# A loop over turns that arms a hint of its closing branch at the top of every iteration

**Profile.** One profiled execution on the slowest core, in us unless ns is written; L12 is line 12 of the kernel. 1 busy time (PEld: TensorE's weight loads), 2 busy tenths in 40 slices (PEclk: granted clock), 3 DMA queues, 4 the chain that ended last, 5 costly groups with the idle time before them and its releaser, 6 DMA issues.

```text
span 3805.1 us, 72572 instructions
## 1 busy us (share of the span) xinstructions
PE 3319.7 (87%) x21293; PEld 1989.2 (52%) x21508; DVE 2606.3 (68%) x7331; ACT 1670.3 (44%) x3059; POOL 1268.6 (33%) x2337
## 2 busy tenths in 40 slices
PE   6788898889898998989989899897988979889897
PEld 4454555455554555545555455554555545555454
DVE  4676766757677576775767757777667675677764
ACT  2436344354443543445435444354443444434534
POOL 4224332343223432234322343233422334233333
PEclk8899999999999999999999999999999999999998
DMA  2110100101101011020110201101001010010110
GB/s 58 23 24 21 23 7 21 42 2 24 27 2 43 2 24 26 2 43 2 24 26 3 43 1 24 26 7 38 6 19 27 19 26 12 13 23 20 21 23 4
DMA packets 62097, 78.06 MB, mean 21 GB/s; under 512 B 8264, under 2 KB 55888, under 8 KB 60048
## 3 DMA queue, kind: packets, MB, share of 16 engines
q1 hardware_dynamic: 59760, 71.55, 8.8%
q10 hardware_dynamic: 1920, 1.57, 0.1%
HBM read 9.13 MB, written 4.19 MB: 4 GB/s over the span
## 4 chain that ended last, share of the span: by engine, by line
PE 61%; DVE 21%; issue 8%; POOL 4%; ACT 4%; DMA 1%; ACTq 1%; DVEq 1%; POOLq 0%; SPq 0%
PE bank L739 8%; PE bank L835 7%; PE bank L733 7%; DVE nmax L1401 6%; PE bank L751 6%; PE bank L821 5%; PE bank L619 5%; PE bank L629 5%; PE bank L783 3%; PE bank L577 3%; DVE stats L1156 2%; PE bank L784 2%; DVE work L1342 1%; POOL roots L1058 1%; ACT work L988 1%
## 5 line engine op out<-in xcount | busy, mean ns | idle before, releaser
L1401 DVE TENSOR_REDUCE nmax<-bank 128x1 f32<-128x512 f32 (+3 forms) x1408 | 841.5, 636 | 242.3 <-PE bank L784 228.7
L988 ACT ACTIVATE work<-bank 128x512 f32<-128x512 f32 x1280 | 727.1, 601 | 491.1 <-PE bank L821 363.1
L1124 POOL TENSOR_SCALAR_AFFINE_SELECT work<-work 128x256 f32<-128x256 f32 (+1 forms) x1280 | 468.9, 370 | 1032.5 <-ACT work L988 1018.9
L1089 POOL TENSOR_TENSOR work<-work 128x512 f32<-128x512 f32 x384 | 513.3, 1340 | 673.3 <-DVE work L1342 528.1
L821 PE MATMUL bank<-Qs,Ks 128*128 128x256 bf16 (+3 forms) x1928 | 429.6, 300 | 97.9 <-DVE nmax L1401 85.5
L1342 DVE SCALAR_TENSOR_TENSOR work<-work,bank 128x512 f32<-128x512 f32 x384 | 262.7, 684 | 320.9 <-PE bank L739 302.0
L751 PEld LDWEIGHTS bank<-w,work 128*128 128x128 f32 x3072 | 391.3, 191 | 152.4 <-issue 126.8
L783 PE MATMUL bank<-Ks,Qs 128*128 128x128 bf16 (+2 forms) x1536 | 389.5, 287 | 89.4 <-DVE nmax L1401 62.6
L733 PE MATMUL bank<-xT,w 128*128 128x512 f32 x768 | 414.6, 622 | 17.8 <-ACT work L947 14.8
L944 ACT ACTIVATE work<-bank 128x512 f32<-128x512 f32 x384 | 228.4, 595 | 448.2 <-PE bank L733 447.7
L739 PE MATMUL bank<-xT,w 128*128 128x512 f32 x768 | 405.3, 610 | 22.2 <-DVE work L1342 22.1
(11 more groups left out here) (161 smaller groups left out, 4134.6 us busy)
## 6 DMA issues: line engine op xcount, KB each, us to landing
Qs<-Qs SPq DMA_DIRECT2D x64, 288.0 KB
Qs<-q_part SPq DMA_DIRECT2D x96, 128.0 KB
Ks<-k_part SPq DMA_DIRECT2D x288, 32.0 KB
Kd<-Ks SPq DMA_DIRECT2D x32, 216.0 KB
Qs<-Qs SPq DMA_DIRECT2D x64, 96.0 KB
Xin<-in_x SPq DMA_DIRECT2D x16, 256.0 KB, 5.5
out_x<-X SPq DMA_DIRECT2D x16, 256.0 KB, 2.3
w<-in_w SPq DMA_DIRECT2D x3, 768.0 KB, 6.2
```

The lines of the kernel that those rows point to most:

```text
L988: A(E[s][:, m % RING, :], bank[:, ring_bank(("t", (g, u)), s), :], ACT.Exp, scale=float(HD) ** -0.5).then_inc(e_ready[s].sem, 1)
L1089: G.tensor_tensor(gT[s][:, u % GR, :], upT[s][:, u % 2, :], h1T[s][:, u % 2, :], ALU.mult)\
L1124: G.affine_select(out=v, in_=v, compare_op=ALU.is_ge, fill=0.0, base=0, pattern=pat, channel_multiplier=-1).then_inc(e_masked[s].sem, 1)
L1401: V_.tensor_reduce(nmax[s][:, g % 2, heads[0]:heads[0] + c, t], src, AX_X, ALU.max, negate=True).then_inc(mx_used[s].sem, 1)
```

**Old kernel.**

| | before |
|---|---|
| median of 3 runs | 3811.1 us (3802.32 to 3811.62) |
| the profiled execution | 3806.99 us, span 3805.1 us |
| mean granted TensorE clock | 0.959 |
| PE busy | 3319.7 us (87%), 21293 matmuls |
| DVE busy | 2606.3 us (68%), 7331 instructions |
| ACT busy | 1670.3 us (44%), 3059 instructions |
| POOL busy | 1268.6 us (33%), 2337 instructions |
| chain that ended last | PE 61%, DVE 21%, issue 8%, POOL 4%, ACT 4% |
| instruction queues q8 and q14 | 186 packets, 3.05 MB and 231 packets, 1.89 MB |

**Task.**

```python
x = x + 0.5 * ffn0(layernorm(x))     # top 2 of 8 experts, relu, dense over the experts
x = x + attn0(layernorm(x))          # one head of 128, causal softmax
x = x + 0.5 * ffn0(layernorm(x))
x = x + 0.5 * ffn1(layernorm(x))     # 16 heads of 8 over 4 kv heads, rotary, causal softmax,
                                     # then a mixture: top 2 of 4 experts, silu gate, hidden 384
x = x + linear_attn(layernorm(x))    # x + ((x Wq)(x Wk)^T)(x Wv) P, no softmax
x = x + 0.5 * ffn1(layernorm(x))
```

**Patch.** The loop is opened through the program object instead of through the engine, for the same single engine and with the same bounds, and with one more argument. With that argument the loop's first instruction on each engine, in every iteration, is a hint that names the branch at the loop's end and says that it will be taken. The body, the counter and the branch are otherwise as they were. This holds for all five instruction streams (SyncE, TensorE, ScalarE, GpSimd and VectorE), since all of them walk through this function.

```diff
             turn(0, False)
-            with eng.Fori(1, TURNS - 1) as t:
+            with nc.Fori(1, TURNS - 1, engines=[eng.engine], hint_back_edge=True) as t:
                 if own:
                     own.enter(t, 1)
                 turn(t, False)
```

**Outcome.** Change in run time: -0.18%.

The changed kernel took 3802.2 us at the median of 22 runs (3796.38 to 3810.40), the kernel before 3810.7 us (22 runs). The ratio is 0.9982, 95% interval 0.9976 to 0.9989: 0.18% faster, about 7 us (0.0018 x 3810.7 = 6.9). The ratio is not the quotient of the two medians, which differ by 8.5 us. A second comparison of the two kernels gave 0.9973 (0.9962 to 0.9984). The profiled execution took 3800.84 us, its span is 3799.0 us, 6.1 us under that of before.

What follows compares the result with a forecast made beforehand. It took TensorE and its handovers with VectorE to bound most of a turn, the change acting only at five loop edges: 16.5 us won less 1.8 us at the exit, about 15 us, giving 3796 us, range 3786 to 3812 us.

Steps and rivals of the forecast that it cites:

- the class next to the likeliest: Whole kernel: time within 0.3% of before, chance 0.36; faster by over 0.3% had 0.56, slower by over 0.3% 0.08.
- That the waits at the edge are code fetches and lie on the path: Five taken loop branches: near 4 us of issue each is instruction fetch, paid by all engines together; 19.3 us removable at most.
- 16.5 us from the edges: Five taken closing branches: some 3.3 us an edge come back, since some tenths remain and TensorE's stall is shorter than VectorE's.
- TensorE would be freed along with VectorE: Loop edge: both engines' fetch stalls, 3.34 us on TensorE and 3.91 us on VectorE, shrink, returning some 3.3 us an edge.
- the start of a turn had no slack: Start of next turn: nothing swallows the gain, since VectorE's statistics head a chain through GpSimd to TensorE's transposes.
- 1.8 us for the exit: Loop exit: hint wrong once, code behind may be fetched on the path at one edge's price, 3.6 us; half put in.
- The other side: Loop body: hint lost, edges stay, early fetch disturbs nearby code, 18 us extra, 3829 us; slower by over 0.3% had 0.08.

**Why the prediction was right in its direction and half wrong in its size.**

The forecast was 3796 us, 15 us faster, with faster by over 0.3% as the likeliest outcome; 3802.2 us came, 0.18% faster (ratio 0.9982, 0.9976 to 0.9989), inside the range of 3786 to 3812 us, but in the class next to the likeliest. The forecast was a sum of two terms, 16.5 us won at the loop's closing branch less 1.8 us lost when the loop is left. Both were mis-sized to the same side: at the branch 11.3 to 13.2 us came, behind the loop 6.7 us went.

**The main cause.** The main cause of the small gain is that the hint wins at the taken branches and loses more than half of that again when the loop is left. The hint does what it is for on VectorE: at the five taken branches its wait fell from 3.9 us (5.05 us at the first) to about 0.83 us, and by the start of the last turn the changed kernel was 12.8 us ahead. Then 6.7 us were lost again in the code behind the loop, because the hint also said "taken" in the last iteration, where the branch falls through: from there to the end the trace needs 437.2 us instead of 430.5 us. With the hint taken from a register, so that it is right at the exit too, the same stretch takes 431.9 us and the kernel 3791.4 us, where the kernel before took 3806.1 us (ratio 0.9961, 0.9949 to 0.9974). With the hint saying "not taken" in the first five iterations and "taken" in the last, where it is wrong, the kernel is slower than before, 3813.1 us against 3806.6 us (1.0015, 1.0002 to 1.0027).

**That the waits at the edge are code fetches and lie on the path: right.** The argument was five pieces of the chain with nothing but issue, a turn apart, as many as taken branches. An instruction that only hints at a branch shortened them, so they had to do with what follows a branch. The instruction packets in the traces agree: in the kernel before, one of queue q8 starts at 1506.64 us, 1.1 us after TensorE's second taken branch began, and TensorE stands; where the hint took, one starts at 1498.35 us, 3.1 us before that branch at 1501.45 us, and TensorE goes on after 0.49 us. The Trainium skill, "Runtime: NRT & Kernel Launch", section "Instruction fetch mechanics", says that a taken branch to code outside the engine's small window has to wait for a DMA fetch of the target; the trace agrees, with 3.63 to 4.77 us of issue on VectorE in the kernel before. The same section calls the prefetch purely sequential; with the hint it is not so here, as the 0.83 us show.

**16.5 us from the edges: over-sized.** At the edges 13.2 us came in this trace and 11.3 us in a second one. VectorE did get back the 16.5 us (5.05 - 0.88 at the first edge, about 3.1 at each of the other four), but the path did not get all of it. The step that failed is that TensorE would be freed along with VectorE, and that the start of a turn had no slack. TensorE's hint took at the second, fourth and fifth edge of one trace and at the fifth alone of the other. Where it did not take, TensorE's own wait is now on the chain, and when its warm-up matmuls (of zeros) are done it has no wait left for VectorE's normalized input. The chain at the first edge, and the timeline at the third:

```profile
1039.20 3.02 issue
...
1042.23 1.91 PE bank L592 x4
```

```profile
1975.15 1.06 PE L577 MATMUL bank<-ident,XN 128*128 128x128 f32 x4
```

What an edge costs the path can be read on TensorE, from the start of the last eight matmuls of the old turn to the end of the eight gate matmuls of the new one. In the kernel before, at the second edge, that is 1518.02 - 1505.38 = 12.64 us; in the changed kernel it is 1512.16 - 1501.33 = 10.83 us. The last matmuls of the old turn in the timeline of before and of the changed kernel:

```profile
1505.38 1.16 PE L751 MATMUL bank<-w,work 128*128 128x128 f32 x8 [0.47 <-POOL work L1089]
```

```profile
1501.33 1.16 PE L751 MATMUL bank<-w,work 128*128 128x128 f32 x8 [0.47 <-POOL work L1089]
```

The same at all edges, in us; a star stands where TensorE's hint took:

| hint | edge 1 | 2 | 3 | 4 | 5 | sum |
|---|---|---|---|---|---|---|
| none (before) | 14.53 | 12.64 | 13.92 | 12.66 | 13.92 | 67.7 |
| VectorE alone | 11.52 | 11.70 | 11.66 | 10.55 | 10.39 | 55.8 |
| all but TensorE | 10.10 | 11.34 | 11.61 | 11.54 | 11.60 | 56.2 |
| all (the change) | 11.71 | 10.83* | 11.58 | 10.82* | 9.56* | 54.5 |
| all, second trace | 11.99 | 11.66 | 11.58 | 11.58 | 9.56* | 56.4 |

So the edges gave 11.3 to 13.2 us in all four, with or without the hint on TensorE. The trace with VectorE's hint alone begins its last turn 17.8 us earlier than before, though its edges gave 11.9 us; the rest lies between the edges, and no cause of it is shown beyond the scatter of executions.

Where TensorE's hint took, it did its warm-up matmuls early and stood until the normalized input came. At the second edge of the changed kernel it stood 3.61 us, and then worked the four transposes in 1.12 us and the eight gate matmuls in 1.87 us; in the kernel before these took 0.66 and 1.03 us at the same edge, in the timeline:

```profile
1515.62 0.66 PE L577 MATMUL bank<-ident,XN 128*128 128x128 f32 x4 [1.27 <-DVE XN L1180]
...
1516.99 1.03 PE L613 MATMUL bank<-Wg,xT 128*128 128x8 f32 x8
```

That is 0.46 + 0.84 = 1.3 us back at this edge. The granted clock goes with it. The windows of these instructions, the changed kernel first (stretch in us, its length, busy time and count of PE, PEld, DVE, ACT and POOL, granted clock, DMA share, GB/s):

```profile
1508.50:1511.90 3.40, 3.35 (x16) 2.79 (x16) 3.25 (x6) 0.60 (x1) 0.00 (x0) 0.50 0.30 88
```

```profile
1515.60:1518.00 2.40, 2.12 (x17) 1.69 (x18) 2.40 (x5) 0.60 (x1) 0.00 (x0) 1.00 0.00 0
```

The granted clock was 0.50 (the lower level, 1.2 GHz) in the first and 1.00 (the higher, 2.4 GHz) in the second. The length of the wait alone does not tell which comes. In the kernel before, at the third edge, the same transposes took 1.12 us after a wait of 1.34 us (granted clock 0.50); in the changed kernel, at the fifth edge, they took 0.66 us after 2.81 us (1.00):

```profile
1982.79 1.12 PE L577 MATMUL bank<-ident,XN 128*128 128x128 f32 x4 [1.34 <-DVE XN L1180]
```

```profile
2902.09 0.66 PE L577 MATMUL bank<-ident,XN 128*128 128x128 f32 x4 [2.81 <-DVE XN L1180]
```

So the lower clock takes back part of what a freed TensorE wins at two of its three edges, and that the hint brings the lower clock about is not shown. With the hint on TensorE alone nothing was gained (ratio 1.0000, 0.9992 to 1.0009), and with it on all engines but TensorE the kernel took 3799.8 us beside 3799.2 us with all: what TensorE's hint is worth is too small to be seen. With VectorE's alone it was 3793.0 us against 3806.1 us (0.9973).

**1.8 us for the exit: the term that was mis-sized most in proportion.** It was half the price of one edge, put in for code behind the loop that may have to be fetched on the path. It measured 6.7 us, and nothing of it is at the branch, where VectorE went on after 0.22 us. It comes 20 to 77 us after each engine's own closing branch: VectorE waits 1.74 us at 3382 us, GpSimd 2.5 us at 3390 us, ScalarE 1.9 us at 3433 us, each with a packet of an instruction queue within 0.7 us of the wait's start. Three engines pay at different times, all in a stretch where the chain passes through them, so that the prices add up: 1.73 + 2.40 + 1.42 = 5.6 us on the chain, of the 6.7 us. With the hint on VectorE alone, wrong at the exit there and nowhere else, the stretch cost only 1.1 us more than before.

**The other side, a hint lost over the long body so that the kernel takes 3829 us: did not happen** on VectorE. On TensorE the hint was without effect at two of five edges, at four of five in a second trace, and no more was paid than a wait of the size that was there before.

**What to carry to other kernels.**

A long loop body can pay a code fetch at every taken closing branch, on each engine for itself (here 3.6 to 4.8 us on VectorE and 3.7 to 4.0 us on TensorE); look for pieces of issue of the same length a turn apart, and count them. A hint that always says "taken" is wrong once, and here the bill came behind the loop, once on each of three engines and at three different times: price it as a sum over engines, not as one more edge, and let the hint follow the loop counter if the loop is short. When one of two engines that wait side by side is freed, the other's wait sets the gain. Put hints where the chain passes: here the hint on VectorE alone (ratio 0.9973), or on all engines and right at the exit (0.9961), did at least as well as the change (0.9982 and 0.9973).

**What the runs showed of the hardware that was not expected.**

- TensorE's hint is not reliable from one edge to the next, with the same code at the same place: its closing branch lasted 3.89, 0.49, 3.77, 0.51 and 1.44 us in one trace of the changed kernel and 4.17, 4.07, 3.97, 3.97 and 1.20 us in the other. Where it did not take, TensorE's instruction packet starts 1.1 to 1.2 us after the branch begins, as without a hint; where it took, 1.1 to 3.1 us before. VectorE's took at all five edges in every trace where it said "taken" there. What decides it on TensorE was not tried and stays open.
- With the hint on TensorE alone VectorE's wait at the edge grew from 3.9 us to 6.3 us at the second edge, and was 4.5 us or more in its queue at each of the five, against 3.6 us at four of five before. The stretch at the edge, as in the table above, sums to 75.3 us there against 67.7 us before. One trace shows it, of the slowest of the twelve executions of that kernel (3818.3 us), and the kernel's time did not move (1.0000), so it is told as seen and not explained.
- A wrong hint on TensorE alone showed no price behind the loop: 430.7 us against 430.5 us. With the hint on VectorE alone the stretch took 431.6 us, 1.1 us more than before.
- The hint that is wrong at the exit and says "not taken" before cost 3.4 us behind the loop in its trace, where the change cost 6.7 us, though both are wrong at the same branch. ScalarE's late fetch was missing there. Why the first is cheaper is open.
